# Two buffers for h, uneven last pieces, and the projection ahead of the next transposes

## The diff under test

h gets a second buffer, in memory that the unused copy of the projection (`pj`) had, and `h_copy(n)` waits for the projection of group n - 2 in place of that of n - 1. The four last pieces cover 2, 4, 5 and 5 groups in place of 4 each, and the first copy on DVE follows the first piece in place of the second. The constants put project(n) in the turn ahead of turn_h(n + 1) in place of behind it, and h_copy(n + 2) ahead of log_var(n). Two fillers follow the first transposes and the first three projections, in place of four. The branches for `n >= VECTOR_STEPS`, which no group took (VECTOR_STEPS was Q), are gone.

```diff
-        hT = sb("hT", [128, R, C], f32)[:, :, :]
+        hT = [sb("hT", [128, R, C], f32)[:, :, :], rw[:, 0:RC].rearrange("p (r c) -> p r c", r=R)]
-        H_PIECES = 4
+        H_GROUPS = (0, 2, 6, 11, Q)
+        H_PIECES = len(H_GROUPS) - 1
...
         def last_pieces(slots_of, k):
-            px = slice(k * NPX // H_PIECES, (k + 1) * NPX // H_PIECES)
+            px = slice(H_GROUPS[k] * R, H_GROUPS[k + 1] * R)
...
-        TURN_H, H_COPY, FIX, PROJECT, RESIDUAL, STAT_A, STAT_B, MOMENTS = 109, 102, 97, 92, 90, 80, 79, 76
-        PROJ_COPY = 90
-        LOG_VAR, ROOT, MINUS, MEAN_ROOT, NORM_A, NORM_B, TURN_X, X_HIGH, X_LOW = 75, 72, 74, 70, 65, 62, 52, 51, 42
+        TURN_H, H_COPY, FIX, PROJECT, RESIDUAL, STAT_A, STAT_B, MOMENTS = 111, 106, 99, 96, 90, 80, 79, 76
+        LOG_VAR, ROOT, MINUS, MEAN_ROOT, NORM_A, NORM_B, TURN_X, X_HIGH, X_LOW = 73, 71, 74, 69, 65, 62, 52, 51, 42
...
-        FILLERS, GAP_FILLERS, COLD_GROUPS = 22, 4, 3
+        FILLERS, GAP_FILLERS, COLD_GROUPS = 22, 2, 3
...
             def h_copy(n):
                 a.wait_ge(t1_done, n + 1)
-                wait_from_one(a, wout_done, n)
-                a.activation(hT, PT, ACT.Identity, bias=eps_h[:, 0:1]).then_inc(hT_ready, 1)
+                wait_from_one(a, wout_done, n - 1)
+                a.activation(hT[n % 2], PT, ACT.Identity, bias=eps_h[:, 0:1]).then_inc(hT_ready, 1)
...
             for k in range(H_PIECES):
                 last_softplus(k)
-                if k == 1:
+                if k == 0:
                     first_h_copy()
...
             def turn_h(n):
-                p.wait_ge(h_ready, CHUNKS - BATCH + 1 + n * H_PIECES // Q)
+                p.wait_ge(h_ready, CHUNKS - BATCH + sum(1 for first in H_GROUPS if first <= n))
                 wait_from_one(p, hT_ready, n)
...
             def project(n):
-                projection_read(n)
+                wait_from_one(p, x1_ready, n)
```

More of the change, by code:

```diff
@@ L145, in metaformer_half_image @@
         ysum = wk[:, 10 * RC:11 * RC].rearrange("p (r c) -> p r c", r=R)
-        hT = sb("hT", [128, R, C], f32)[:, :, :]
+        hT = [sb("hT", [128, R, C], f32)[:, :, :], rw[:, 0:RC].rearrange("p (r c) -> p r c", r=R)]
         acc = outs
-        pj = rw[:, 0:2 * RC].rearrange("p (s r c) -> p s r c", s=2, r=R)
         XLOADS = 8
@@ L301, in metaformer_half_image @@
         x1_ready = sem("x1_ready")
-        proj_out = sem("proj_out")
         st2 = sem("st2")
@@ L425, in metaformer_half_image @@
         SUM_PAIRS, SUM_TILE, FINAL = -8, -12, -23
-        VECTOR_STEPS = Q
-        FILLERS, GAP_FILLERS, COLD_GROUPS = 22, 4, 3
+        FILLERS, GAP_FILLERS, COLD_GROUPS = 22, 2, 3
         TURNS = range(-TURN_H, (Q + 2) * R * QUARTERS)
@@ L650, in fix_corner @@
                     g.wait_ge(hT_ready, n + 1)
-                    g.tensor_tensor(hT[:, :, 0], hT[:, :, 0], fac[:, n * R // BH, n * R % BH:n * R % BH + R],
+                    g.tensor_tensor(hT[n % 2][:, :, 0], hT[n % 2][:, :, 0], fac[:, n * R // BH, n * R % BH:n * R % BH + R],
                                     ALU.mult).then_inc(hT_fixed, 1)
@@ L668, in spread_sum @@
                 g.tensor_tensor(wsel[:, n % TD], wt1[:, :, :], wt2[:, :, :], ALU.add).then_inc(w_ready, 1)
[L670 to L674, removed]
             def sum_pairs(n, r):
@@ L726, in _ @@
             g.memset(xc[:, :, :, C - 1:C], 1.0).then_inc(ones_ready, 1)
-            pieces = ((minus_mean, MINUS), (mean_root, MEAN_ROOT), (share_sum, SHARE_SUM), (residual, RESIDUAL), (fix_corner, FIX), (spread, SPREAD), (spread_sum, SPREAD_SUM),
+            pieces = ((minus_mean, MINUS), (mean_root, MEAN_ROOT), (share_sum, SHARE_SUM), (fix_corner, FIX), (spread, SPREAD), (spread_sum, SPREAD_SUM),
                       (final, FINAL))
@@ L926, in _ @@
             pieces = ((h_copy, H_COPY), (log_var, LOG_VAR), (root, ROOT), (first_norm, NORM_A), (second_norm, NORM_B),
-                      (x_high, X_HIGH), (gap_exp, GAP_EXP),
-                      (proj_copy, PROJ_COPY))
+                      (x_high, X_HIGH), (gap_exp, GAP_EXP))
             for u in TURNS:
@@ L1172, in last_softplus @@
                 v.wait_ge(logp, (CHUNKS - BATCH) // PAIR + k + 1)
-                px, first = slice(k * NPX // H_PIECES, (k + 1) * NPX // H_PIECES), (CHUNKS - BATCH) * CH
+                px, first = slice(H_GROUPS[k] * R, H_GROUPS[k + 1] * R), (CHUNKS - BATCH) * CH
                 v.scalar_tensor_tensor(out=hs[:, first:C, px], in0=last_v(k), scalar=0.0,
@@ L1190, in first_h_copy @@
                 v.wait_ge(t1_done, 1)
-                v.tensor_scalar(hT, PT, EPS_SCAN, None, ALU.add).then_inc(hT_ready, 1)
+                v.tensor_scalar(hT[0], PT, EPS_SCAN, None, ALU.add).then_inc(hT_ready, 1)
             for k in range(H_PIECES):
                 last_softplus(k)
-                if k == 1:
+                if k == 0:
                     first_h_copy()
             def residual(n):
[L1199 to L1202, removed]
+                v.wait_ge(wout_done, n + 1)
+                v.wait_ge(x2_in[n // LSTEPS], 16)
+                v.tensor_tensor(x1[:, n], PW, xin[:, n], ALU.add).then_inc(x1_ready, 1)
             def stat(n, r0, r1):
@@ L1396, in turn_h @@
                 ins.then_inc(t1_done, 1)
[L1398 to L1403, removed]
             def project(n):
@@ L1412, in project @@
                 for r in range(R):
-                    ins = p.matmul(PW[:, r], hT[:, r], wf[:, :], start=False, stop=r == R - 1)
+                    ins = p.matmul(PW[:, r], hT[n % 2][:, r], wf[:, :], start=False, stop=r == R - 1)
                 ins.then_inc(wout_done, 1)
@@ L1436, in base @@
                 p.wait_ge(xTl_ready, n + 1)
-                projection_read(issued(n, BASE_MM, PROJECT))
+                wait_from_one(p, x1_ready, issued(n, BASE_MM, PROJECT))
                 wait_from_one(p, acc_init, n)
```

## The program it belongs to

```python
def ref(x):                                   # x: 4 x 128 x 128 x 128 (B, H, W, C)
    u = ln_c(x)                               # layer norm over C
    gate_B = sigmoid(circular_conv7x7(u, gB)) # one 7 x 7 filter per channel
    b_t = circular_conv7x7(u, B) * gate_B
    a_t = A_on_7x7 * sigmoid(circular_conv7x7(u, gA))   # decay: non-zero values on a 7 x 7 patch only
    h = exp(heinsen_scan_log(...)[-1])        # 8 steps, from log(softplus(b_t) + 1e-6)
    x = x + h @ W_out + b_out
    t = x.reshape(B, H * W, C)
    v = ln_t(t)
    p = softmax(v @ router_w + router_b)      # 8 experts, the 2 largest, normalised
    return t + sum_k p_k * (v @ expert_w[i_k] + expert_b[i_k])
```

## The kernel as it stood

| | before |
|---|---|
| time of the profiled execution, us | 265.74 |
| span of the slowest core, us | 264.2 (cores 261.5 to 264.2) |
| mean granted clock of the cores | 0.966 to 0.982 |
| PE, DVE, ACT, POOL busy, us | 211.0, 219.6, 203.1, 171.3 |
| share of the chain that ended last: PE, DVE, issue, ACT | 42%, 24%, 16%, 5% |
| first transposes of h; last projection starts, us | 112.34; 210.6 |

### One profiled run, no edit

The page is one execution under the profiler, slowest core; times in us unless marked ns, Lnnn a source line. Parts: engine busy times, 40 slices in busy tenths (PEclk is TensorE's granted clock), DMA queues, the critical chain, the costliest instruction groups (busy, mean ns, idle before and its releaser), DMA issues.

```text
span 264.2 us, 8126 instructions; the slowest of 8 cores (261.5 to 264.2 us)
## 1 busy us (share of the span) xinstructions
PE 211.0 (80%) x1962; PEld 145.0 (55%) x1962; DVE 219.6 (83%) x901; ACT 203.1 (77%) x543; POOL 171.3 (65%) x364
## 2 busy tenths in 40 slices
PE   0006764977999999998889999999999987777881
PEld 0003221337999999576766766776666644433440
DVE  2788999788775675877889999999999999989775
ACT  2289979865277969658979989999989988766672
POOL 8943112537999972602326788788787787787883
PEclk9999999599999999999999999999999999999996
DMA  6835711286466763395000110111100111110012
GB/s 172 266 106 172 168 25 27 28 214 192 126 180 187 201 187 102 89 318 232 1 4 1 43 41 4 41 46 40 43 37 8 41 41 43 40 43 19 24 42 79
DMA packets 16642, 24.27 MB, mean 92 GB/s; under 512 B 7318, under 2 KB 8020, under 8 KB 16595
## 3 DMA queue, kind: packets, MB, share of 16 engines
q1 hardware_dynamic: 16595, 23.74, 30.6%
HBM read 19.01 MB, written 4.72 MB: 90 GB/s over the span
## 4 chain that ended last, share of the span: by engine, by line
PE 42%; DVE 24%; issue 16%; ACT 5%; DMA 5%; SPq 4%; POOL 2%; DVEq 1%; ACTq 0%; POOLq 0%
PE PS L1381 7%; PE PS L1459 7%; PE PS L1461 6%; PE PS L1460 6%; DVE work L1279 5%; DVE stats L1044 4%; PE PS L1413 4%; DMA hs<-xb 3%; SPq L475 2%; PE PS L1422 2%; PE PS L1395 2%; DMA toep<-tap_table 2%; DVE XN L1093 1%; DVE work L1153 1%; PE PS L1348 1%
## 5 line engine op out<-in xcount | busy, mean ns | idle before, releaser
L894 ACT ACTIVATE work<-PS,wsel 128x128 f32<-128x128 f32 x256 | 79.2, 384 | 14.0 <-PE PS L1461 13.7
L1279 DVE SCALAR_TENSOR_TENSOR work<-PS,wsel,work 128x128 f32<-128x128 f32 x192 | 65.3, 341 | 8.4 <-PE PS L1461 2.4
L1459 PE MATMUL PS<-weh,XN 128*128 128x384 f16 (+1 forms) x128 | 44.9, 351 | 10.1 <-DVE work L1279 4.8
L1381 PE MATMUL PS<-toep,XN 128*128 128x112 f16 x768 | 44.0, 220 | 2.2 <-DVE XN L1093 1.4
L1461 PE MATMUL PS<-weh,XN 128*128 128x384 f16 (+1 forms) x128 | 45.0, 352 | 0.0
L1460 PE MATMUL PS<-wel,XN 128*128 128x384 f16 (+1 forms) x128 | 45.0, 351 | 0.0
L1381 PEld LDWEIGHTS PS<-toep,XN 128*128 128x128 f16 x768 | 43.3, 98 | 2.7 <-issue 2.6
L680 POOL TENSOR_TENSOR work<-work 128x512 f32<-128x512 f32 x31 | 39.5, 1275 | 3.2 <-ACT work L894 3.2
L912 ACT ACTIVATE work<-XN,nmr,rstd 128x127 f32<-128x127 f32 x64 | 28.8, 528 | 0.0
L1459 PEld LDWEIGHTS PS<-weh,XN 128*128 128x128 f16 x128 | 12.4, 97 | 28.5 <-issue 23.8
L1348 PE MATMUL PS<-XN,perm 128*128 128x512 f16 x36 | 18.6, 516 | 11.7 <-DVE XN L1088 8.4
(11 more groups left out here) (158 smaller groups left out, 542.6 us busy)
## 6 DMA issues: line engine op xcount, KB each, us to landing
toep<-tap_table SPq DMA_DIRECT2D x64, 128.0 KB, 3.2
hs<-xb SPq DMA_DIRECT2D x9, 512.0 KB, 5.1
XN<-xt SPq DMA_DIRECT2D x8, 512.0 KB, 10.1
y<-work SPq DMA_DIRECT2D x15, 256.0 KB, 2.0
tap_table<-work SPq DMA_DIRECT2D x32, 16.0 KB
raw<-expert_w SPq DMA_DIRECT2D x1, 448.0 KB
wlast<-expert_w SPq DMA_DIRECT2D x1, 448.0 KB, 4.5
hs<-xb SPq DMA_DIRECT2D x1, 320.0 KB, 2.9
```

Of the source, the lines that this page charges most:

```text
L894: ins = a.activation(ys[:, r, e * C:(e + 1) * C], PY[2 * (r % 2) + 1][:, e * C:(e + 1) * C], ACT.Copy, scale=wsel[:, n % TD, r, DV + e:DV ...
L1279: v.scalar_tensor_tensor(out=acc[:, n % OD, r], in0=PY[2 * (r % 2)][:, e * C:(e + 1) * C], scalar=wsel[:, n % TD, r, e:e + 1], in1=acc[:, ...
L1381: ins = p.matmul(into[:, :, :, lo:hi], XN[:, c, xl, s * WB:s * WB + NBLK], taps[:, :, :, u:u + hi - lo, wl], start=t == 0, stop=t == len(t ...
L1459: p.matmul(bank, hi, wh[s], start=True, stop=False)
```

## Expected

It took PE and DVE to be near their limits from 136 us on, so only 110 to 136 us counted. There 1.0 us won, about 0.6 given back and perhaps 0.3 from fewer fillers made 0.7: 265.5 us, between 263.6 and 267.2.

## Measured

New time over old: 1.061, so slower.

The changed kernel takes 281.63 us (median of 4 runs, 280.45 to 282.72) against 265.68 us for the kernel before beside it: a ratio of 1.061, 95% interval 1.058 to 1.064. It is slower by about 16 us.

A forecast was written before the change was run, and what follows sets the result against it.

The forecast's parts named there:

- only reorders: Steady steps from 136 us on: no matmul, copy or vector operation is taken out, with PE and DVE near their limits.
- so the sum is decided between 110 and 136 us: Gain or loss was expected only where h goes over from the last pieces into the first rounds.
- 1.0 won, about 0.6 given back: Between 110 and 136 us: 1.0 us gained, about 0.6 us lost to longer rounds from copy to copy.
- 1.0 and 0.3 us: Between 110 and 136 us: 1.0 us won, perhaps 0.3 more from eight fillers fewer ahead of x's first transposes.
- Its share for the first transposes: First transposes at 112.34 us: a smaller first piece gains at most 1.0 us, some 0.8 counting the vector queue.
- 0.3 to 0.5 us in each of three rounds: Rounds from copy to copy grow this much, as transposes stand behind projection, two fillers and, from the third group, the correction.
- the 0.6 in the sum: Between 110 and 136 us: the loss of about 0.6 us taken off the 1.0 us won.
- The way to the other side that I named: Between 110 and 136 us, fewer fillers and longer gaps halve TensorE's granted clock: 269.5 us; slower by over 1% had 0.09.
- three rounds of 1.9 us: PE work between 110 and 136 us that takes up to twice as long at half clock, ending at 269.5 us.
- The 0.7 us forecast as won: Whole kernel: 1.0 us won, about 0.6 given back, perhaps 0.3 from fewer fillers, giving 265.5 us.
- what is won ahead of: Between 125 and 130 us ACT is busy 4.88 of 5 us, so earlier gains are not all kept; no size given.

## Looking back

### Why the prediction was wrong

**The main cause.** The constant PROJECT went from 92 to 96, which put the projection of h behind the first expert tile of a group, where the transposes of h, a piece of PE's work without an expert tile, already stood. With that constant alone put back, and all else of the change kept, the kernel took 265.18 us against 265.9 us for the kernel before (ratio 0.997, 0.994 to 0.999). With that constant alone changed in the kernel before it took 280.78 us, in one run. The change as a whole took 281.63 us.

**The step that failed: the change "only reorders" the steady steps, "so the sum is decided between 110 and 136 us".** PE's work in a group is the same, and PE was busy 9.91 of 10 us there, so I took the order for free. It was not: of the 14.5 us by which the span grew, 11.4 lie in the expert part, behind 136 us, 1.25 us in each steady group (8.01 to 9.26 us). The expert products go through two sets of PSUM banks: the kernel lets PE start a tile only when the tile two before it has been weighed, so PE can be at most two tiles ahead of ACT and DVE, which weigh them and were themselves busy 9.39 and 9.76 of 10 us. Ahead of a group's first tile stand the base, the transposes of x and the router; behind it stood only the transposes of h (0.7 us). With the projection (1.25 us with its bias) put there too, the second tile came so late that ACT and DVE idled 1.19 and 1.14 us, and PE, with no free bank, idled 1.14 us two tiles later. Neither of the two busy sides can make that up. The arrangements show it step by step: transposes alone behind the first tile, 8.01 us a group; projection alone, 8.66; both, 8.90 with the transposes first and 9.26 with the projection first. With the projection behind the second and the transposes behind the third tile, and the projection still ahead of the next transposes, a group took 8.10 us and the kernel 267.41 us against 266.7. So the order is free in this kernel only where it leaves no long gap between two tiles.

**The second step: "1.0 won, about 0.6 given back" in the hand-over**, which is the stretch from the first exponential of the last pieces to the first expert matmul. The win is real: with the projection put back behind the second tile the hand-over fell from 24.7 to 23.7 us, by the smaller first piece, the second buffer and the fewer fillers together, for which the forecast had 1.0 and 0.3 us. Its share for the first transposes was too large: they started 1.77 us after the first exponential in place of 2.29, 0.5 us sooner and not 0.8. What was given back is 5.1 us: 28.8 us with the whole change against 23.7 with the transposes first. It has three parts.

- The projection ahead of the transposes, as I had meant it, costs 1.0 us: with the old order of copy and logarithm the hand-over was 24.7 us, against 23.7. My own 0.3 to 0.5 us in each of three rounds adds up to 0.9 to 1.5 us; the 0.6 in the sum didn't follow from it.
- A loop that I had not counted costs 2.6 us more, 27.3 us on the four cores that kept full clock. The change also puts each copy on ACT ahead of the logarithm and root of two groups earlier. POOL's queue holds the product made from that root ahead of the correction. So copy, logarithm, root, product, correction, projection, transposes and the next copy became one loop. A correction whose copy was done at 119.07 us began at 119.91, behind the product; with the old order it began 0.13 us after its copy. The Trainium skill says on its page "PSUM — Partial Sum Buffer", section "Engine vs sequencer instructions", that the queues of ScalarE, VectorE and GpSimdE are strictly first in, first out; the trace agrees, with the 0.84 us for which a ready correction stood behind the product.
- The clock costs the last 1.5 us, on the slowest core.

**The way to the other side that I named: the clock.** On the slowest core it did fall, to 0.53 of full speed from 120 to 122 us and 0.61 from 122 to 124 us, after PE had idled 2.14 us for the correction. It is a smaller part: the projection took 1.91 us in place of 1.05, its bias 0.58 in place of 0.38, two fillers 1.06 in place of 0.59, which is 1.5 us in all, and the hand-over there is 1.5 us longer than on the four cores that kept full clock (28.8 and 27.3 us). Nor does that wait bring it by itself: those four cores had it too (2.13 to 2.14 us). The fewer fillers alone don't bring it either: with as few of them and the transposes ahead of the projection every window from 112 to 142 us shows 1.00. I had put this way at three rounds of 1.9 us, up to twice as long, and 269.5 us; doubled in full they would add 5.7 us, more than that end allows, and about one round was hit. The Trainium skill's page "TensorE: Matmul & The Clock Gate", section "What's actually happening", names two levels, 1.2 and 2.4 GHz; 1.91 us for eight matmuls that take 1.05 us at 1.00 fits the lower one for most of them.

**The 0.7 us forecast as won.** With the projection put back the kernel won 0.7 us (0.3%, interval 0.1% to 0.6%), just the forecast's number, but by luck: that kernel keeps the old order of transposes and projection, so the 0.6 us that the forecast took off isn't in it, and its terms would give 1.3 us. That "what is won ahead of" a busy ACT "isn't all kept" isn't shown: the whole hand-over, behind that stretch, was still shorter by 1.0 to 1.1 us on every core, and the interval of the kernel's time (0.2 to 1.5 us) takes in both numbers.

**Still open:** how the 1.0 us splits among the small piece, the buffer and the fillers; and why the clock fell on some cores and not on others that had waited as long. In the kernel before with only PROJECT changed the hand-over was 26.8 us; by its trace 0.6 us of the 2.1 over 24.7 lie with the first piece and 1.3 with the two more fillers in each of three rounds, but no run changed these alone.

### What to carry to other kernels

Where one engine feeds two others through two sets of banks and all three are nearly full, the place of the feeder's other work counts as much as its sum. Look at how long the feeder goes without a product at the worst place, and put each piece behind another product; moving 1.25 us of work by one tile cost 1.2 us in each of the steady groups. Before an operation is moved ahead on one engine, write down what its inputs stand behind in the queues of all the others. Of the two reorderings here the hand-over took 23.7 us with the copies moved alone, 24.7 with the projection moved alone, and with both, which close a loop, 27.3 us at full clock and 28.8 where the clock fell.

### What the runs showed of the hardware

In one execution the eight cores ran the same queues and each waited 2.13 to 2.14 us for the same correction, and the granted clock went different ways: on three cores it fell to between 0.50 and 0.65 from 120 to 124 us, on one core only later, to 0.50 from 134 to 136 us, and on four it stayed at 1.00 to the first expert tile. So one core's trace is not enough to say what such a wait does to the clock; the hand-over differed by 1.5 us from it.

That a change of one place in PE's queue lowers DVE's busy time from 29.1 to 24.7 us in 30 (150 to 180 us), with the clock at 1.00 in both, was not expected. Nor was how steady such a pattern is: eight groups in a row the same wait of 1.14 us came back ahead of the same tile's matmuls, in the change and with the transposes first alike.
